# Two-layer windowed attention: another order of the attention's products, maxima and sums

**Profiler page.** One profiled execution on the slowest core, in us unless ns is written; L12 is line 12 of the kernel. 1 busy time (PEld: TensorE's weight loads), 2 busy tenths in 40 slices (PEclk: granted clock), 3 DMA queues, 4 the chain that ended last, 5 costly groups with the idle time before them and its releaser, 6 DMA issues.

```text
span 115.7 us, 2399 instructions; the slowest of 8 cores (114.4 to 115.7 us)
## 1 busy us (share of the span) xinstructions
PE 105.9 (91%) x919; PEld 83.1 (72%) x923; DVE 75.8 (66%) x196; ACT 56.2 (49%) x96; POOL 22.4 (19%) x33
## 2 busy tenths in 40 slices
PE   5998999978599999899999999999999899999890
PEld 2464449955378887686789797997799678877580
DVE  5877327531975996499500768999629686994671
ACT  0345976530276888810331240764404778888600
POOL 8990070000000024220000000600002650222210
PEclk9999999999999999999999999999999999999999
DMA  2984007357759885011000000265556100000003
GB/s 58 159 242 146 0 0 207 111 162 219 194 139 240 261 281 158 7 21 11 0 0 6 0 0 0 77 185 147 172 169 203 42 6 0 3 0 6 0 6 99
DMA packets 7050, 10.80 MB, mean 93 GB/s; under 512 B 847, under 2 KB 6209, under 8 KB 7040
## 3 DMA queue, kind: packets, MB, share of 16 engines
q1 hardware_dynamic: 7040, 10.66, 33.5%
HBM read 4.56 MB, written 0.30 MB: 42 GB/s over the span
## 4 chain that ended last, share of the span: by engine, by line
PE 68%; DVE 13%; ACT 6%; DMA 4%; issue 4%; SPq 2%; DVEq 0%
PE bank_b L571 8%; PE bank_c L590 7%; PE bank_b L719 5%; PE bank_a L698 5%; PE bank_a L598 5%; PE bank_a L492 4%; PE bank_a L534 4%; DMA head_consts<-in_head_consts 3%; PE bank_b L492 3%; PE bank_b L522 3%; ACT probs L1116 3%; PE bank_c L719 2%; PE bank_c L561 2%; DVE rel L855 2%; SPq L410 2%
## 5 line engine op out<-in xcount | busy, mean ns | idle before, releaser
L1116 ACT ACTIVATE probs<-bank_b 98x784 f32<-98x784 f32 x24 | 19.0, 807 | 2.5 <-PE bank_b L571 2.3
L876 DVE TENSOR_REDUCE neg_max<-bank_a 98x2 f32<-98x392 f32 x28 | 15.2, 559 | 4.1 <-PE bank_a L534 4.0
L571 PE MATMUL bank_b<-q_aug,k_aug 128*98 128x196 f32 x96 | 13.3, 264 | 1.3 <-ACT q_aug L1088 0.9
L1252 POOL TENSOR_TENSOR attn<-attn,sums 128x196 f32<-128x196 f32 x10 | 6.0, 601 | 43.6 <-DVE sums L901 40.9
L571 PEld LDWEIGHTS bank_b<-q_aug,k_aug 128*98 128x98 f32 x96 | 10.5, 163 | 2.7 <-ACT q_aug L1088 1.7
L590 PE MATMUL bank_c<-probs,v_aug 128*32 128x196 f32 x192 | 11.3, 334 | 1.1 <-ACT probs L1116 1.1
L492 PE MATMUL bank_b<-idle 128*128 128x512 bf16 x30 | 9.6, 445 | 1.2 <-DVE idle L1000 1.2
L522 PEld LDWEIGHTS bank_b<-full,rel_w 96*84 96x84 f32 x112 | 9.8, 162 | 0.5 <-issue 0.3
L522 PE MATMUL bank_b<-full,rel_w 96*84 96x56 f32 x112 | 10.1, 257 | 0.0
L534 PE MATMUL bank_a<-k_aug,q_aug 128*98 128x196 f32 x56 | 9.8, 267 | 0.1
L1088 ACT ACTIVATE q_aug<-bank_c 4x784 fp32r<-4x784 f32 x6 | 4.9, 816 | 7.5 <-PE bank_c L561 7.5
(11 more groups left out here) (128 smaller groups left out, 203.4 us busy)
## 6 DMA issues: line engine op xcount, KB each, us to landing
conv_w<-in_conv_taps SPq DMA_DIRECT2D x3, 771.8 KB
q_aug<-rel SPq DMA_DIRECT2D x16, 128.6 KB
q_aug<-high SPq DMA_DIRECT2D x8, 147.0 KB
k_aug<-high SPq DMA_DIRECT2D x8, 147.0 KB
q_aug<-low SPq DMA_DIRECT2D x4, 147.0 KB
k_aug<-low SPq DMA_DIRECT2D x4, 147.0 KB
w_o<-in_w_o SPq DMA_DIRECT2D x2, 288.0 KB
w_qkv<-in_w_qkv SPq DMA_DIRECT2D x1, 432.0 KB
```

Source lines behind the costliest of these rows:

```text
L571: ins = mm(tile_b(use)[0:HALF, m, z * T:(z + 1) * T], k_aug[:, p, i, m, z * HALF:(z + 1) * HALF], q_aug[:, p, i, m, :], start=True, stop=True)
L876: v.tensor_reduce(neg_max[:, i, n // 4, :, n % 4], tile_a(use)[0:HALF, 0:2 * T].rearrange("p (z t) -> p z t", z=2), AX_X, ALU.max, negate= ...
L1116: s.activation(probs[0:HALF, pair % PROBS].rearrange("p m z t -> p m (z t)"), tile_b(use)[0:HALF, :, 0:2 * T], ACT.Exp).then_inc(b_done_of ...
L1252: v.tensor_tensor(attn[:, i, q, 0:T], attn[:, i, q, 0:T], sums[:, q, 0:T], ALU.mult).then_inc(attn_ready, 1)
```

**Timings so far.**

| what | before |
|---|---|
| time, median of 3 runs | 118.89 us (117.21 to 347.13) |
| time of the profiled execution | 117.75 us |
| its span, slowest core (all: 114.4 to 115.7) | 115.7 us |
| PE / DVE / ACT / POOL busy | 91% / 66% / 49% / 19% |
| first attention, first to last product | 27.8 to 53.0 us |
| second attention, first to last product | 86.7 to 112.5 us |
| chain that ended last, by engine | PE 68%, DVE 13%, ACT 6%, DMA 4% |

**Reference program.**

```python
def layer(x):                      # x: 16 images, 14x14 tokens, 192 channels, 12 heads of 16
    q, k, v = qkv(group_norm(x))   # layer 1: layer_norm(dwconv3x3(.)) of each
    attn = einsum('bqd,bkd->bqk', q * scale, k)
    attn = attn + rel_h[..., None] + rel_w[..., None, :]   # from q and position tables
    attn = softmax(attn, axis=-1)  # 196 x 196 for each head
    o = einsum('bqk,bkd->bqd', attn, v)                    # layer 1: o + q
    return x + o @ proj_w.T + proj_b
```

**Patch.**

```diff
-        ("aug", 0): 8, ("max", 0): 6, ...   ("aug", 1): 0, ("max", 1): 3}
+        ("aug", 0): 8, ("max", 0): 3, ...   ("aug", 1): 0, ("max", 1): 1}
+STEPS = (
+    "S4 F0 S5 S6 F1 M0 S7 T0 S8 m0 S9 M1 S10 T1 S11 S12 T2 S13 M2 T3 S14 S15 V0 S16 S17 M3 T4 S18 T5 S19 S20 V1 M4 S21 "
+    "T6 S22 T7 S23 V2 T8 M5 T9 V3 P0 T10 T11 V4 P1 V5 P2 P3 P4 P5",
+    "S4 F0 F1 R0 R1 M0 S5 S6 T0 m0 S7 S8 S9 M1 S10 T1 S11 S12 S13 T2 T3 S14 M2 S15 V0 S16 M3 S17 T4 S18 T5 S19 S20 V1 M4 "
+    "S21 S22 T6 T7 S23 V2 T8 M5 T9 V3 P0 T10 T11 V4 P1 V5 P2 P3 P4 P5")
@@ PE
             def transpose_max(layer, i, f):
...
+                rows = 2 * FP
                 if (i, f) == (0, 0):
+                    rows = 2
...
-                    for p in range(FP):
-                        b_wait_done(pe, ("first", layer, i, p))
+                    b_wait_done(pe, ("first", layer, 0, 0))
                 else:
-                    for n in (4 * f + 2, 4 * f + 3):
+                    for n in range(4 * f, 4 * f + 4):
                         a_wait_done(pe, ("scores", layer, i, n))
+            def transpose_max_rest(layer):
+                use = ("max_rest", layer, 0, 0)
+                a_wait_free(pe, use)
+                b_wait_done(pe, ("first", layer, 0, 1))
...
             def scores_t(layer, i, p):
-                a_wait_done(pe, ("max", layer, i, p // FP))
+                a_wait_done(pe, ("max_rest" if (i, p) == (0, 1) else "max", layer, i, p // FP))
@@ DVE
             def attention(layer):
-                for p in range(FP):
-                    maxima_first(layer, p)
-                maxima(layer, range(2 * FP, 2 * FP + 6))
-                for part in range(G * PARTS - 2):
...
-                    if part >= LAG:
-                        normalise(layer, *divmod(part - LAG, QUADS))
-                    maxima(layer, [NH * i + n for i, n in later_heads(part)])
-                for quad in range(G * PARTS - 2 - LAG, G * QUADS):
+                if layer == 0:
+                    maxima(layer, 4, 4)
+                    maxima_first(layer, 0)
+                    maxima(layer, 5, 5)
+                    maxima_first(layer, 1)
+                    maxima(layer, 6, 23)
+                    dve.wait_ge(sums_padded, 1)
+                else:
+                    maxima_first(layer, 0)
+                    maxima(layer, 4, 4)
+                    maxima_first(layer, 1)
+                    maxima(layer, 5, 23)
+                for quad in range(G * QUADS):
                     normalise(layer, *divmod(quad, QUADS))
@@ ACT
+            def save_max_half(layer, p):
+                use = ("max_rest" if p else "max", layer, 0, 0)
+                rows = 2 * FP if p else 2
+                a_wait_full(act, use)
+                s.activation(q_aug[0:rows, p, 0], tile_a(use)[0:rows, 0:T].unsqueeze(1).to_broadcast([rows, 2, T]),
+                             ACT.Copy).then_inc(a_done_of(use), 1)
...
-                save_max(layer, 0, 0)
+                save_max_half(layer, 0)
+                softmax(layer, 0, 0)
+                save_max_half(layer, 1)
                 if layer:
                     ln_rstds(2)
-                for p in range(FP):
-                    softmax(layer, 0, p)
                 save_max(layer, 0, 1)
+                softmax(layer, 0, 1)
                 softmax(layer, 0, 2)
-                for part in range(1, G * PARTS - 2):
-                    save_max(layer, *divmod(part + 1, PARTS))
-                    softmax(layer, *divmod(2 * part + 1, PAIRS))
-                    take_attn(layer, *divmod(part - 1, QUADS))
-                    softmax(layer, *divmod(2 * part + 2, PAIRS))
+                save_max(layer, 0, 2)
+                softmax(layer, 0, 3)
...
-            square(2)
             save_ahead(0)
+            square(2)
             attention(1)
```

More of the change, by code:

```diff
@@ L67 @@
 LAYERS = 2
-LAG = 2
 PROBS = 4
@@ L74 @@
 WARM = {"start": 8, "low rank": 2, ("mean", 0, 0): 2, ("var", 0, 0): 3, ("xn", 0): 6, ("rel", 0, 0): 0, ("rel", 0, 1): 0,
-        ("aug", 0): 8, ("max", 0): 6, ("mean", 1, 0): 2, ("mean", 1, 1): 5, ("var", 1, 0): 0, ("var", 1, 1): 1, ("xn", 1): 3,
+        ("aug", 0): 8, ("max", 0): 3, ("mean", 1, 0): 2, ("mean", 1, 1): 5, ("var", 1, 0): 0, ("var", 1, 1): 1, ("xn", 1): 3,
         ("conv", 0): 0, ("conv", 1): 0, ("conv", 2): 4, ("ln", 0): 7, ("ln", 1): 4, ("rel", 1, 0): 0, ("rel", 1, 1): 0,
-        ("aug", 1): 0, ("max", 1): 3}
@@ L80, in attention_steps @@
-def attention_steps(layer):
[L88 to L102, removed]
+        ("aug", 1): 0, ("max", 1): 1}
@@ new lines @@
+STEPS = (
[4 rows of a table added]
+def attention_steps(layer):
+    kinds = {"S": ("scores", NH), "F": ("first", PAIRS), "M": ("max", PARTS), "m": ("max_rest", PARTS),
+             "T": ("scoresT", PAIRS), "V": ("values", QUADS), "P": ("project", QUADS)}
+    steps = []
+    for step in STEPS[layer].split():
+        n = int(step[1:])
+        if step[0] == "R":
+            steps.append(("residual", 1, n))
+        else:
+            product, per_image = kinds[step[0]]
+            steps.append((product, *divmod(n, per_image)))
@@ L103, in attention_steps @@
     if layer == 0:
         steps += [("mean", 0, 0), ("mean", 1, 0), ("var", 0, 0), ("var", 1, 0)]
[L105 to L112, removed]
+    return steps
 def attention_uses_a(layer):
@@ L117, in attention_uses_a @@
     for product, i, n in attention_steps(layer):
-        if product in ("scores", "max"):
+        if product in ("scores", "max", "max_rest"):
             uses += [(product, layer, i, n)]
@@ L151 @@
         TILE_A[use] = 2
+    elif use[0] == "max_rest":
+        TILE_A[use] = 3
     elif use[0] == "scores" and use[2:] in ((0, 4), (0, 5)):
@@ L256, in build @@
         biases_made, biases_taken, sums_padded, out_w_ready = sem("biases_made"), sem("biases_taken"), sem("sums_padded"), sem("out_w_ready")
-        a_full = [sem(f"a_full{n}") for n in range(3)]
-        a_done = [sem(f"a_done{n}") for n in range(3)]
+        a_full = [sem(f"a_full{n}") for n in range(4)]
+        a_done = [sem(f"a_done{n}") for n in range(4)]
         b_full = [sem(f"b_full{n}") for n in range(2)]
@@ L290, in tile_a @@
         def tile_a(use):
-            return bank_c[:, 1] if TILE_A[use] == 2 else bank_a[TILE_A[use]]
+            return bank_c[:, 3 - TILE_A[use]] if TILE_A[use] >= 2 else bank_a[TILE_A[use]]
         def tile_b(use):
@@ L554, in transpose_max @@
                     keep_warm(tile_a(use)[:, 0:T], WARM["max", layer])
-                    for p in range(FP):
-                        b_wait_done(pe, ("first", layer, i, p))
+                    b_wait_done(pe, ("first", layer, 0, 0))
                 else:
-                    for n in (4 * f + 2, 4 * f + 3):
+                    for n in range(4 * f, 4 * f + 4):
                         a_wait_done(pe, ("scores", layer, i, n))
                 for z in range(2):
-                    ins = mm(tile_a(use)[0:2 * FP, z * HALF:(z + 1) * HALF], neg_max[:, i, f, z], ident[0:HALF, 0:HALF],
+                    ins = mm(tile_a(use)[0:rows, z * HALF:(z + 1) * HALF], neg_max[:, i, f, z, 0:rows], ident[0:HALF, 0:HALF],
+                             start=True, stop=True)
+                ins.then_inc(a_full_of(use), 1)
+            def transpose_max_rest(layer):
+                use = ("max_rest", layer, 0, 0)
+                a_wait_free(pe, use)
+                b_wait_done(pe, ("first", layer, 0, 1))
+                for z in range(2):
+                    ins = mm(tile_a(use)[0:2 * FP, z * HALF:(z + 1) * HALF], neg_max[:, 0, 0, z], ident[0:HALF, 0:HALF],
                              start=True, stop=True)
@@ L580, in values @@
                     pe.wait_ge(v_ready, i + 1)
-                elif q == 0 and i == 0:
+                if q == 0 and i == 0:
+                    a_wait_done(pe, ("max_rest", layer, 0, 0))
+                if q == 0 and i == 0 and layer == 0:
                     a_wait_done(pe, ("v", 0))
@@ L665, in attention @@
                         transpose_max(layer, i, n)
+                    elif product == "max_rest":
+                        transpose_max_rest(layer)
                     elif product == "scoresT":
@@ L870, in low_k, with maxima @@
                 dve.sem_inc(a_done_of(use), 1)
-            def maxima(layer, heads):
-                for i, n in (divmod(head, NH) for head in heads):
+            def maxima(layer, first, last):
+                for i, n in (divmod(head, NH) for head in range(first, last + 1)):
                     use = ("scores", layer, i, n)
@@ L913, in attention @@
             def attention(layer):
-                for p in range(FP):
-                    maxima_first(layer, p)
-                maxima(layer, range(2 * FP, 2 * FP + 6))
-                for part in range(G * PARTS - 2):
-                    if layer == 0 and part == LAG:
-                        dve.wait_ge(sums_padded, 1)
-                    if part >= LAG:
```

(42 more changed lines are left out.)

**Outcome.** Change in run time: +1.5%.

The changed kernel took 120.29 us (median of 4 runs, 119.93 to 120.5), beside 118.93 us for the kernel before on the same chip: 1.015 times as long, 95% interval 1.0094 to 1.0207. Predicted were 115.4 us, and faster.

The account below looks back on a forecast made before the run. It took a ring of waits between PE, DVE and ACT to bound both attentions, with ACT nearly full afterwards. Gains of 1.1 + 0.2 + 0.8 + 0.8 = 2.9 us from 118.3 gave 115.4 us, 8 in 10 between 113.8 and 117.5.

Parts of the forecast that it names:

- The first exponential of the first attention starts 0.9 us earlier: Opening of the first attention: the first exponential can start after one pair's maximum, about 0.9 us earlier.
- The forecast's own terms: First attention's opening: about 0.93 us off the maxima, less some 0.55 for the single maximum, and about 0.4 off the save.
- The third exponential starts 1.1 us earlier: First attention: as ACT stood idle between saves, the third exponential comes about 1.1 us earlier.
- The second attention gains 0.2 us: Second attention's opening: only the shorter save counts, less 0.4 us for the second half, about 0.2 us gained.
- Twenty-four exponentials make ACT nearly full: ACT: 24 exponentials of 0.807 us, leaving it nearly full after the change.
- Singly placed products take 0.4 us of ACT's short waits per attention: Both attentions: products placed singly take another 0.4 us of ACT's short waits in each.
- A projection in the last wait gives 0.4 us per attention: Attention ends: one projection of about 0.75 us goes into the wait for the last exponential; 0.4 us counted per attention.
- The late sums cost nothing: DVE: maxima take 13 us per attention, so they end before PE needs the first normalised quad.
- my strongest way to a slower time: Last maximum stays late, six sums queue behind it, projections wait 1 to 1.5 us per attention: 121 us; chance of slower 0.06.
- The clock stays at full with fewer keep-warm products: PE loses five keep-warm products in total; with much work around them the granted clock was expected to stay at full.

**Why the prediction was wrong.**

Main cause of the measured outcome: the new order puts PE before two waits that the old one did not have. In the second attention one head's scores were moved to the front, into the PSUM tile from which ACT still had to save the first residual. PE waited 0.67 us, the first scores began 0.97 us later (6.52 us against 5.55 us after the residual's first product), and every later step with them. In the first attention a head of image 1 was moved ahead of a pair of transposed scores that were ready; it waited 0.8 to 1.1 us on seven cores for its rows. With both moves put back, and nothing else, the kernel equalled the one before: ratio 1.0002 (0.9942 to 1.0062), and the cores at full clock went from 116.4 to 115.4 us, against 115.2 before. Of the 1.03 us that the two attentions together became shorter, 0.86 are the second's, 0.17 the first's.

That is why the kernel became slower. Why it did not become faster even without these waits, where 2.9 us were forecast, is a second matter, and here the prediction's base was wrong: it counted idle time of ACT as gain, and PE had next to none to give. From the first transposed scores to the first projection PE stood idle for 0.25 of 13.84 us in either attention of the kernel before (medians of eight cores). With both moves put back the same stretch took 14.75 us. Of the 0.91 us more, 0.14 to 0.20 us are idle time, and the rest is work on PE, of which the second turn of the maxima is 0.43 us; how the remainder splits is not shown. In the first attention this ate the whole opening: transposed scores 0.90 us earlier, first projection at 17.87 us after the first score in both kernels.

Point by point:

- *The first exponential of the first attention starts 0.9 us earlier.* Right: the transposed scores ahead of it came 3.12 us instead of 4.02 us after the first score, on all cores. The forecast's own terms (0.93 less 0.55, plus 0.4) make 0.78.
- *The third exponential starts 1.1 us earlier.* This is the step that failed first. On a core at full clock it started 7.59 us after the first score, beside 7.62 us before. I followed ACT's idle time and did not ask what else PE waits for in its own order once it runs ahead: image 1's rows landed 6.7 us after the first score, and before the change PE did not come to them until 7.4 us. With the transposed scores freed this exponential did start 0.94 us earlier (6.67 us, median), but on seven cores the products behind the landing kept their place. On all eight cores of the changed kernel the normalisation that ends the first attention began 21.64 to 21.67 us after image 1's first scores, whenever these could start (6.14 to 7.12 us).
- *The second attention gains 0.2 us, as the residual's save that starts at 89.80 us is left alone.* Wrong in sign: its transposed scores came 0.37 us later, since I took that save's start as given, and the moved scores pushed it back. With them put back they came 0.50 us earlier than before the change, more than was forecast, but the first projection came 0.41 us later (24.62 us against 24.21) and that attention ended at 31.55 us, against 31.48 before: nothing reached the end.
- *Twenty-four exponentials make ACT nearly full.* They are those of both attentions together, twelve in each. In the dense stretch of the first attention ACT was busy 11.60 of 14.00 us on core 2 before, and PE 13.33: the engine to plan for was PE.
- *Singly placed products take 0.4 us of ACT's short waits per attention.* The opposite: the idle time ahead of the twelve exponentials grew by 0.9 us in each (1.53 to 2.44 us in the first, 0.88 to 1.77 in the second). Turned maxima and values as neighbours take 1.10 us with the change back to scores, parted 1.40 us. With five places joined again, in the kernel with both moves put back, the waits shrank (1.41 to 1.10 us and 1.78 to 1.36), yet the spans at full clock fell by 0.15 us only (115.4 to 115.25). The second turn of the maxima (0.43 us on PE) stands in no term of the forecast, and the second save (0.47 us on ACT) only in the second attention's. The opening by itself in the old order made the kernel slower, ratio 1.0173 (1.0108 to 1.0237): the second exponential waited 0.70 us more for PE.
- *A projection in the last wait gives 0.4 us per attention.* Half right. In the second attention it is 3.75 us instead of 4.29 us from the last values to the end, less 0.2 us, since those values stand behind the projection and start 0.35 us after the last exponential instead of 0.15 us. In the first it gave nothing: from the last values to the normalisation that ends it, it is 7.33 us before and 7.34 after, as DVE's work behind them sets that time and not PE's, and the values themselves came 0.21 us later behind the last exponential. That is 0.34 us gained and 0.21 us lost, where 0.8 was forecast. The 0.21 us are also nearly all that the first attention still lacked (28.41 against 28.18 us) once both moves had been put back.
- *The late sums cost nothing.* Right here, and more: PE's projections in the changed kernel waited for no sum, and with the two early sums back among the maxima it took 2.1 us longer (118.5 against 116.4 us). The same move in the old order costs 1.0 us. So my strongest way to a slower time had its mechanism right and its place wrong: it is real in the old order, where the first projection stood 0.48 us behind a sum.
- *The clock stays at full with fewer keep-warm products.* Right: 1.00 over both attentions of a core in either kernel.

The sum's terms were idle time taken at full value, though each is a gain only if the engine that fills it has time to spare and every later wait moves along.

**What to carry to other kernels.**

When an order is changed on an engine that takes its work strictly in turn, look up for each operation that moves forward what it waits for: the tile that it writes as well as the rows that it reads, and when these came free in the trace of before; one early operation that waits stops all that are ready behind it. Idle time of the second engine is a gain only if the busiest engine has idle time too (here 0.25 of 13.84 us), and only as far as the next fixed event, such as the landing of a transfer. A stage's end is where the next stage can start, and not the last product. And test the parts of a new order alone and in place: the same move of the sums was worth 2.1 us in one order and cost 1.0 us in the other.

**What the runs showed of the hardware.**

PE's change between kinds of products has a price that its busy share does not show as such: turned maxima, values and the change back to scores took 1.10 us side by side, and 1.40 us with a head's scores between them (those 0.18 us left out). A weight load for scores (98 columns) starts 0.17 us late behind turned maxima (4 columns) and 0.31 us late behind values (32 columns), while between those two there is no gap. The Trainium skill ("TensorEngine Tiling (Array Packing)", section "Key Properties") says that a change of the tiling mode drains the engine; the gap of 0.31 us behind the values would fit that, and no run here shows the mode itself, or that it is the cause of either gap.

PE takes its products in the order of the program as far as waits go: transposed scores that were ready stood still for 0.77 us behind a product without its rows. Side by side, two kinds can still overlap in the records: on core 2 of the kernel before, three products of the first quad's values start at 35.51 us, and the last of the turned maxima ahead of them in the program at 35.59 us. The Trainium skill ("TensorE: Matmul & The Clock Gate", section "Step-by-step: what each phase is for") states that matmuls stay in program order; these records do not agree with it, and the wait of 0.77 us does.

The granted clock falls near the start on some cores of every kernel, in code that all share. On core 0 of the changed kernel (windows of the timeline; the columns are the stretch, its length, busy time and instructions of PE, PEld, DVE, ACT and POOL, the granted clock, the DMA share and GB/s):

```profile
8.00:10.00 2.00, 2.00 (x15) 1.28 (x14) 0.77 (x8) 0.00 (x0) 1.30 (x3) 1.00 0.82 257
10.00:12.00 2.00, 1.51 (x7) 0.60 (x7) 1.80 (x7) 1.68 (x4) 0.00 (x0) 0.65 0.09 33
12.00:13.50 1.50, 1.50 (x5) 0.81 (x4) 0.26 (x3) 1.50 (x2) 0.00 (x0) 0.50 0.00 0
13.50:15.00 1.50, 1.50 (x5) 0.63 (x5) 0.00 (x0) 0.78 (x1) 0.00 (x0) 0.83 0.00 0
```

and on the same core before, with the same gap of 0.49 us (ahead of 10.45 us there, 10.74 us here) and the same products behind it:

```profile
12.00:13.50 1.50, 1.50 (x5) 0.80 (x6) 0.00 (x0) 1.50 (x2) 0.00 (x0) 1.00 0.00 0
```

At 0.50 of full speed, 1.2 GHz, six keep-warm products took 2.74 us instead of 1.47. The engine had been busy from 8.00 to 10.00 us and then, ahead of 10.74 us, idle for 0.49 us. By the Trainium skill ("TensorE: Matmul & The Clock Gate", section "What's actually happening") the clock has two levels, 1.2 and 2.4 GHz; this trace agrees: in shorter windows it reads 0.50 up to 14.00 us and 1.00 from 14.25 us on, so the 0.65 and 0.83 are stretches that hold both. Twenty of 104 cores of the kernel before (13 runs) and 10 of 32 of the changed one (4 runs) ended with a mean of under 0.99, and were about 1.6 us later; with a slowest-of-eight metric such a core sets most of the times, which is why the spans at full clock tell these kernels apart better.
